# Folding FFN hidden units in pairs on VectorE ahead of the W2 matmuls, in a fused attention and FFN block

### Which function is being tuned?

```python
# x: 4 x 2048 tokens, 512 features, f32
def attention(x):              # per token: 16 heads of 32 attend to one another
    q = x @ Wq + bq
    kv = (x @ Wdown + bdown) @ Wup + bup          # latent of 128
    q, k, v = q[16, 32], kv[16, :32], kv[16, 32:]  # for each token
    # RoPE turns q and k of a token by the same angle
    att = softmax(einsum('bthd,btgd->bthg', q, k) / sqrt(32))
    return einsum('bthg,btgd->bthd', att, v).reshape(B, T, 512) @ Wout + bout

def ffn(x):                    # M = 64 units, INNER = 16 each
    s = x @ Win + bin_                            # b t 64
    h = relu(s[..., None] * W1 + b1)              # b t 64 16
    g = einsum('btmh,mh->btm', h, W2) + b2        # b t 64
    return g @ Wout + bout

x = x + attention(layernorm(x))
x = x + ffn(layernorm(x))
```

### What does the change do?

The relu of a unit weighted by W2 is `sign(W2) * relu(s * W1 * |W2| + b1 * |W2|)`. GpSimd works out the signs and sizes of W2 once and multiplies W1 and b1 by the sizes. After ScalarE's 8 ReLU tiles, VectorE adds tile n, times the product of the two signs, to tile n+4 (4 instructions of 128 x 256), and TensorE sums the 4 folded tiles with 4 diagonal matrices of signs: 8 products for each block where there were 16.

The order of stages changes on several engines. TensorE has the two halves of the attention's output product in a row, then the sums over hidden units, the next block's transposes, the head outputs, and the FFN output last; the waits of the next step's scores stand ahead of the last matmul of the FFN output. VectorE turns q's second tile before k, folds the hidden units before it turns v, takes the LayerNorm statistics of each tile right after its sum, and has no copy (`wait_copy`) between statistics and aggregation. ScalarE makes the high part of the FFN input's transposes before the exponentials, the latent's high part between them, and the high part of `g` after the next block's normalisation.

```diff
+            def w2_signs_and_sizes():
+                nc.gpsimd.tensor_scalar(w2_sign[:, :], w2_col[:, :], 0.0, 2.0, ALU.is_ge, ALU.mult).then_inc(w2_sides, 1)
...
             def relus(b, half):
+                if half == 0:
+                    wait_block(act, g_done, TILES, b - 1)
+                    wait_block(act, s_ready, 1, b)
-                for n in range(HALF_I):
+                for n in (2 * half, 2 * half + PAIRED, 2 * half + 1, 2 * half + 1 + PAIRED):
                     last = nc.scalar.activation(h_ffn[:, n, :], s_ffn[:, :], ACT.Relu,
                                                 bias=b1_col[:, n:n + 1], scale=w1_col[:, n:n + 1])
-                    if n % (HALF_I // 2) == HALF_I // 2 - 1:
-                        last.then_inc(h_ready, 1)
+                last.then_inc(h_ready, 1)
...
-                wait_block(dve, bn_done, TILES, b)
-                nc.vector.tensor_copy(wait_copy[:, :, :], stats[:, :, 0:2])
...
+            def fold_hidden(b):
+                for half in range(2):
+                    wait_half(h_ready, b, half)
+                    for n in (2 * half, 2 * half + 1):
+                        last = nc.vector.scalar_tensor_tensor(out=h_ffn[:, PAIRED + n, :], in0=h_ffn[:, n, :],
+                                                              scalar=w2_signs[:, n:n + 1], in1=h_ffn[:, PAIRED + n, :],
+                                                              op0=ALU.mult, op1=ALU.add)
+                    last.then_inc(h_folded, 1)
...
@@ VectorE, step(s, par)
+                if live(s):
+                    turn(s, q_done, q_col, BANK_S, q_turned, [0])
                 if live(s - 2):
                     split_lo(s - 2, oT_hi, oT[HI], oT[LO], oT_split, BANK_OT)
-                if live(s):
-                    turn(s, q_done, q_col, BANK_S, q_turned, [0])
                 if live(s - 1):
                     turn_probs(s - 1)
                 if live(s):
+                    turn(s, q_done, q_col, BANK_S, q_turned, [1])
                     turn(s, k_done, k_col, BANK_XT, k_turned)
-                    turn(s, q_done, q_col, BANK_S, q_turned, [1])
                 if live(s - 1):
                     turn_v_rows(s - 1)
+                if live(s - 3):
+                    fold_hidden(s - 3)
                 if live(s):
                     turn_v(s)
-                if live(s - 3):
-                    g_low(s - 3)
                 if live(s - 2):
                     add_x1(s - 2, par)
+                if live(s - 3):
+                    g_low(s - 3, s)
                 if live(s - 2):
-                    ln2_stats(s - 2)
+                    ln2_aggregate(s - 2)
...
@@ TensorE
-                for n in range(HALF_I):
-                    if n % (HALF_I // 2) == 0:
-                        wait_half(h_ready, b, n // (HALF_I // 2))
+                for n in range(PAIRED):
+                    if n % 2 == 0:
+                        wait_half(h_folded, b, n // 2)
                     for t in range(TILES):
-                        last = nc.tensor.matmul(ps[M * t:M * t + M, BANK_OT + t, 0:P], w2_diag[:, n, :],
-                                                h_ffn[:, n, P * t:P * t + P], start=(n == 0), stop=(n == HALF_I - 1))
+                        last = nc.tensor.matmul(ps[M * t:M * t + M, BANK_OT + t, 0:P], sign_diag[:, n, :],
+                                                h_ffn[:, PAIRED + n, P * t:P * t + P], start=(n == 0), stop=(n == PAIRED - 1))
...
@@ TensorE, step(s, par)
                 if live(s - 2):
                     out_product(s - 2, 0, (s_centered, TILES, s - 1))
+                    out_product(s - 2, 1, (s_centered, TILES, s - 1))
                 if live(s - 3):
                     hidden_sums(s - 3, (oT_split, 2, s - 2))
-                if live(s - 2):
-                    out_product(s - 2, 1, (s_centered, TILES, s - 1))
                 if live(s + 1):
                     xT_transposes(s + 1)
+                if live(s - 1):
+                    head_outputs(s - 1)
                 if live(s - 3):
-                    ffn_output(s - 3, (oT_split, 2, s - 2))
-                if live(s - 1):
-                    head_outputs(s - 1)
+                    ffn_output(s - 3, (lambda: scores_waits(s)) if live(s) else None, (oT_split, 2, s - 2))
```

More of the change, by code:

```diff
@@ L55 @@
 HALF_I = INNER // 2
+PAIRED = HALF_I // 2
 SCALE = float(DH) ** -0.5
@@ L96, in preln_block @@
         w2_col = sb("w2_col", [P, HALF_I])
+        w2_sign = sb("w2_sign", [P, HALF_I])
+        w2_signs = sb("w2_signs", [P, PAIRED])
+        w2_size = sb("w2_size", [P, HALF_I])
         fold = sb("fold", [P, M])
-        w2_diag = sb("w2_diag", [P, HALF_I, M])
+        sign_diag = sb("sign_diag", [P, PAIRED, M])
         b2_col = sb("b2_col", [P, 1])
@@ L115, in preln_block @@
         square_sum = sb("square_sum", [P, TILES])
-        wait_copy = sb("wait_copy", [P, TILES, 2])
         shift1 = sb("shift1", [P, TILES])
@@ L205, in preln_block @@
         v_ready = sem("v_ready")
-        scores_begun = sem("scores_begun")
         s_done = sem("s_done")
@@ L239, in preln_block @@
         fold_ready = sem("fold_ready")
-        w2_diag_ready = sem("w2_diag_ready")
+        w2_sides = sem("w2_sides")
+        h_folded = sem("h_folded")
         g_done = sem("g_done")
@@ L404, in add_v_bias @@
                 add_bias(b, v_turned, v_col, bv_col, v_ready)
-            def w2_diagonals():
+            def w2_signs_and_sizes():
+                nc.gpsimd.tensor_scalar(w2_sign[:, :], w2_col[:, :], 0.0, 2.0, ALU.is_ge, ALU.mult).then_inc(w2_sides, 1)
                 nc.gpsimd.tensor_tensor(fold[:, :], ident[:, 0:M], ident[:, M:2 * M], ALU.add).then_inc(fold_ready, 1)
+                pool.wait_ge(w2_sides, 1)
+                nc.gpsimd.tensor_tensor(w2_sign[:, :], w2_sign[:, :],
+                                        minus_one[:, 0:1].to_broadcast([P, HALF_I]), ALU.add).then_inc(w2_sides, 1)
+                pool.wait_ge(w2_sides, 2)
+                nc.gpsimd.tensor_tensor(w2_size[:, :], w2_col[:, :], w2_sign[:, :], ALU.mult).then_inc(w2_sides, 1)
+                nc.gpsimd.tensor_tensor(w2_signs[:, :], w2_sign[:, 0:PAIRED], w2_sign[:, PAIRED:HALF_I],
+                                        ALU.mult).then_inc(w2_sides, 1)
+                pool.wait_ge(w2_sides, 3)
+                nc.gpsimd.tensor_tensor(w1_col[:, :], w1_col[:, :], w2_size[:, :], ALU.mult).then_inc(w2_sides, 1)
+                nc.gpsimd.tensor_tensor(b1_col[:, :], b1_col[:, :], w2_size[:, :], ALU.mult).then_inc(w2_sides, 1)
                 pool.wait_ge(fold_ready, 1)
-                nc.gpsimd.tensor_tensor(w2_diag[:, :, :], fold[:, :].unsqueeze(1).to_broadcast([P, HALF_I, M]),
-                                        w2_col[:, :].unsqueeze(2).to_broadcast([P, HALF_I, M]),
-                                        ALU.mult).then_inc(w2_diag_ready, 1)
+                nc.gpsimd.tensor_tensor(sign_diag[:, :, :], fold[:, :].unsqueeze(1).to_broadcast([P, PAIRED, M]),
+                                        w2_sign[:, PAIRED:HALF_I].unsqueeze(2).to_broadcast([P, PAIRED, M]),
+                                        ALU.mult).then_inc(w2_sides, 1)
             def ln1_center(b):
@@ L480, in step @@
                     pool.wait_ge(tables_in, 16 * TABLE_DMAS)
-                    w2_diagonals()
+                    w2_signs_and_sizes()
                 if live(s - 1):
@@ L546, in exps, with relus @@
                 nc.scalar.activation(rows, rows, ACT.Exp, scale=SCALE).then_inc(p_exped, 1)
-            def relus(b):
-                wait_block(act, g_done, TILES, b - 1)
-                wait_block(act, s_ready, 1, b)
-                for n in range(HALF_I):
+            def relus(b, half):
+                if half == 0:
+                    wait_block(act, g_done, TILES, b - 1)
+                    wait_block(act, s_ready, 1, b)
+                for n in (2 * half, 2 * half + PAIRED, 2 * half + 1, 2 * half + 1 + PAIRED):
                     last = nc.scalar.activation(h_ffn[:, n, :], s_ffn[:, :], ACT.Relu,
                                                 bias=b1_col[:, n:n + 1], scale=w1_col[:, n:n + 1])
-                    if n % (HALF_I // 2) == HALF_I // 2 - 1:
-                        last.then_inc(h_ready, 1)
+                last.then_inc(h_ready, 1)
             def ln2_apply(b, par):
@@ L612, in step @@
                     ln2_apply(s - 3, 1 - par)
+                    copy_hi(s - 3, x2T_done, x2T[HI], x2T_hi, BANK_OT)
                 if live(s - 1):
                     exps(s - 1, 0)
-                if live(s - 3):
-                    copy_hi(s - 3, x2T_done, x2T[HI], x2T_hi, BANK_OT)
+                if live(s):
+                    latent_hi(s)
                 if live(s - 1):
@@ L619, in step @@
                 if live(s):
-                    latent_hi(s)
                     latent_v_hi(s)
@@ L626, in step @@
                     act.wait_ge(tables_in, 16 * TABLE_DMAS)
```

(90 more changed lines are left out.)

### Where does the old version spend its time?

The page is one execution under the profiler, slowest core; times in us unless marked ns, Lnnn a source line. Parts: engine busy times, 40 slices in busy tenths (PEclk is TensorE's granted clock), DMA queues, the critical chain, the costliest instruction groups (busy, mean ns, idle before and its releaser), DMA issues.

```text
span 907.0 us, 26620 instructions
## 1 busy us (share of the span) xinstructions
PE 853.2 (94%) x10752; PEld 718.9 (79%) x10752; DVE 758.4 (84%) x1165; ACT 530.7 (59%) x1096; POOL 541.2 (60%) x527
## 2 busy tenths in 40 slices
PE   4888999999999999999999999999999999999755
PEld 3667888788888888888888888888888888888644
DVE  4696888888888899888888988888899888888732
ACT  5634656476565656656565576565656756554443
POOL 3576655557665666666556757665566666566330
PEclk9998999999999999999999999999999999999976
DMA  8332323233322332333133233322332333222201
GB/s 249 101 83 77 102 58 88 82 98 102 104 63 76 104 95 86 97 104 86 53 104 104 81 96 100 104 63 76 104 98 84 96 104 92 55 75 76 66 24 47
DMA packets 36116, 80.65 MB, mean 89 GB/s; under 512 B 13424, under 2 KB 13936, under 8 KB 36080
## 3 DMA queue, kind: packets, MB, share of 16 engines
q1 hardware_dynamic: 36080, 80.13, 29.6%
HBM read 38.16 MB, written 16.78 MB: 61 GB/s over the span
## 4 chain that ended last, share of the span: by engine, by line
PE 90%; DVE 5%; ACT 2%; issue 1%; POOL 1%; DMA 0%; ACTq 0%; POOLq 0%
PE ps L992 21%; PE ps L932 19%; PE ps L879 10%; PE ps L976 9%; PE ps L957 7%; PE ps L1005 6%; PE ps L915 6%; PE ps L901 5%; PE ps L943 5%; PE ps L1017 3%; ACT h_ffn L553 0%; DMA x_tok<-in_L_attn_x_dram 0%; ACT xn L515 0%; DVE k_col L693 0%; ACT x_unread L530 0%
## 5 line engine op out<-in xcount | busy, mean ns | idle before, releaser
L400 POOL TENSOR_TENSOR k_col<-k_col,bk_col 128x1024 f32<-128x1024 f32 x32 | 77.3, 2415 | 116.7 <-DVE k_col L693 116.7
L553 ACT ACTIVATE h_ffn<-s_ffn,b_col,w_col 128x256 f32<-128x256 f32 x256 | 129.7, 589 | 2.9
L595 ACT ACTIVATE g_parts<-ps,b_col 64x128 fp32r<-64x128 f32 x64 | 23.3, 364 | 158.8 <-PE ps L957 158.0
L434 POOL TENSOR_TENSOR prob<-prob,p_rsum 128x512 f32<-128x512 f32 x64 | 66.8, 1065 | 73.7 <-DVE p_rsum L757 73.7
L515 ACT ACTIVATE out_tok<-x,shift,rstd 128x512 f32<-128x512 f32 x64 | 48.7, 808 | 67.6 <-POOL shift L394 67.6
L782 DVE TENSOR_TENSOR x<-ps,x_res 128x512 f32<-128x512 f32 x64 | 44.2, 691 | 41.2 <-PE ps L992 40.3
L400 POOL TENSOR_TENSOR v_col<-v_col,bv_col 128x1024 f32<-128x1024 f32 x32 | 77.4, 2420 | 0.0
L452 POOL TENSOR_TENSOR x1b<-x,bo_row 128x1024 f32<-128x1024 f32 x32 | 76.9, 2403 | 0.0
L444 POOL TENSOR_TENSOR x_res<-x_res,bo_row 128x1024 f32<-128x1024 f32 x32 | 76.6, 2394 | 0.0
L932 PE MATMUL ps<-wq_hi,xT_hi 128*128 128x512 f32 x256 | 76.2, 420 | 0.0
L400 POOL TENSOR_TENSOR q_col<-q_col,bq_col 128x1024 f32<-128x1024 f32 x32 | 76.1, 2378 | 0.1
(11 more groups left out here) (116 smaller groups left out, 2258.4 us busy)
## 6 DMA issues: line engine op xcount, KB each, us to landing
x_tok<-in_L_attn_x_dram SPq DMA_DIRECT2D x32, 512.0 KB, 4.0
k_diag<-k_col SPq DMA_DIRECT2D x128, 128.0 KB, 2.4
x_res<-in_L_attn_x_dram SPq DMA_DIRECT2D x32, 512.0 KB, 4.9
out_dram<-out_tok SPq DMA_DIRECT2D x32, 512.0 KB, 3.0
p_diag<-pT SPq DMA_DIRECT2D x256, 32.0 KB, 2.0
h_ffn<-in_L_attn_Wq_dram SPq DMA_DIRECT2D x1, 1024.0 KB, 8.7
stage<-in_L_attn_Wout_dram SPq DMA_DIRECT2D x1, 1024.0 KB, 6.6
x1b<-in_L_attn_Wup_dram SPq DMA_DIRECT2D x1, 512.0 KB, 6.0
```

What stands on the lines that cost most here:

```text
L400: nc.gpsimd.tensor_tensor(v, v, bias_col[:, :].unsqueeze(1).to_broadcast([P, TILES * 32, H]), ALU.add).then_inc(ready, 1)
L434: nc.gpsimd.tensor_tensor(prob[:, t], prob[:, t], p_rsum[:, t, :].unsqueeze(2).to_broadcast([P, QUAD * R, H]), ALU.mult).then_inc(p_ready, 1)
L553: last = nc.scalar.activation(h_ffn[:, n, :], s_ffn[:, :], ACT.Relu, bias=b1_col[:, n:n + 1], scale=w1_col[:, n:n + 1])
```

### How long did it take before?

| | |
|---|---|
| measured, median of 3 | 906.88 us |
| profiled execution | 908.86 us, its span 907.0 us |
| PE busy | 853.2 us (94%) |
| PEld (weight loads) busy | 718.9 us (79%) |
| DVE busy | 758.4 us (84%), 1165 instructions |
| ACT busy | 530.7 us (59%) |
| POOL busy | 541.2 us (60%) |
| chain that ended last | PE 90%, DVE 5%, ACT 2% of the span |
| mean granted TensorE clock | 0.976 |

### What was predicted before the run?

TensorE was taken to bound the steady steps, with VectorE almost as tight. A step of about 24.9 us, 1.2 less, saves 36 us over some 30 full steps: 907 - 36 = 871 us, 80% range 862 to 886.

### Faster or slower?

New time over old: 1.035, so slower.

The changed kernel takes 937.73 us (median of 4 runs, 935.41 to 939.95) beside 907.45 us for the kernel before in the same comparison: a ratio of 1.035, 95% interval 1.0326 to 1.0373. It is slower by 30 us. Its profiled execution took 939.95 us, with a span of 938.0 us and a mean granted TensorE clock of 0.979 (0.976 before).

The account below looks back on a forecast made before the run.

Parts of the forecast that it names:

- the length of a fold: On VectorE, each added 128x256 instruction reading SBUF, back to back, was to take 0.35 to 0.44 us, 1.4 to 1.8 in all.
- The folds well ahead of the sums over hidden units: In each step, VectorE's folds were to end well before TensorE's hidden sums, which now stand behind both output products.
- VectorE's work per step: VectorE's busy time was to go from 23.28 to 23.5 to 23.9 us, some 24.2 with small gaps, under TensorE's step.
- TensorE's step: In the steady steps, TensorE sets the pace; its step was to fall from 26.08 us to 24.7 to 24.9 us.
- the term for the gaps: On TensorE, adjoining output products and score waits hidden behind a matmul were to remove 0.2 to 0.4 us of gaps.
- The halved sums over hidden units: On TensorE, 16 matmul instructions in place of 32 were to take about 0.98 us in place of 1.97 us.
- The ramp and the tail: At start and end, with VectorE and ScalarE exposed at a lower clock, folds were to about cancel the shorter sums' gain.
- The way to the other side: VectorE becomes pacemaker, folds well over 0.5 us, late turns delaying TensorE: 26.3 us a step, about 913 us; slower chance 0.04.

### Why was the prediction wrong?

The forecast was 871 us with a range of 862 to 886, from a kernel that takes 907; the change made it 937.7 us, 3.5% slower. The direction and the size both missed.

**Main cause.** The four folds on VectorE (instructions of 128x256 with both inputs in SBUF) were placed where GpSimd adds the biases to k and q, in 2.4 and 2.6 us. A fold did not complete while such an add ran. One fold took 2.61 us and ended 0.28 us after the add on q did. All 58 folds of the trace that met one of these adds ended 0.28 or 0.29 us after it, and the other 70 took at most 0.49 us. Four folds took 5.1 us a step in place of 1.7. That took VectorE's work from 23.9 us a step, which would have fitted under TensorE's 25.2, to 26.9 us, and the mean step came to 27.26 us for 26.14 before. Three runs show it. With the adds on k and q cut to 16 columns and VectorE untouched, a fold took 469 ns for 1327 and the kernel 873.7 us. With the folds moved ahead of the turn of k, which GpSimd waits for, they took 462 ns each and the complete kernel 876.4 us. With one input of each fold read from PSUM, in the same place beside the same adds, they took 1.61 us for four and the kernel 879.1 us. The Trainium skill says the same in "SBUF — State Buffer", section "SBUF: two separate sides": GpSimd and VectorE share one port pair, taken as an exclusive lock for the whole instruction, and VectorE needs it for an instruction with two SBUF inputs beside a GpSimd instruction that reads SBUF. By that rule the trace agrees: two of the four folds ended only after the add beside them had ended, 1.74 and 2.61 us after they began.

**The step that failed: the length of a fold.** The sum for VectorE put a fold at 0.35 to 0.44 us and four at 1.4 to 1.8 us; in place they took 1.33 us in the mean and 5.1 us. The estimate was taken from VectorE instructions of the same kind (443 ns for 128x256, 349 ns for 64x128) with the first input in PSUM. As a length without contention it was nearly right: 456 ns with a PSUM input, 462 to 469 ns with two SBUF inputs and no add beside. But the instructions it came from had only one SBUF input. The prediction did not ask what GpSimd ran at the place where the folds were put.

**The folds well ahead of the sums over hidden units: missed too, as a result.** TensorE's weight loads for these sums waited 0.8 us a step for the folds, and its FFN output waited 1.2 us a step for g. With the folds moved away from the adds, no matmul of the steady steps waited.

**The warning was in the profile.** The small copy between the LayerNorm statistics and their aggregation took 1202 ns for 4 elements per partition, and the prediction only booked the 1.2 us as a saving. That copy started at 501.09 us and ended at 502.29; GpSimd's add on v ran from 499.86 to 502.26 beside it. In 27 of its 32 executions it met that add and ended 0.02 or 0.03 us after it; in the other five it took 170 or 171 ns. It has one SBUF input, so the number of SBUF inputs alone does not say what is held. What else makes an instruction be held was not tested. This is how the two lines stood in the timeline of the kernel before:

```profile
499.86 2.40 POOL L400 TENSOR_TENSOR v_col<-v_col,bv_col 128x1024 f32<-128x1024 f32 x1
...
501.09 1.20 DVE L685 COPY wait_copy<-stats 128x4 f32<-128x4 f32 x1
```

**VectorE's work per step, forecast at 23.5 to 23.9 us: wrong as built (26.9), right without the contention.** With the folds moved it was 23.91 us. The prediction had seen that VectorE was left about half a microsecond of room, so a surprise of 3.4 us a step could only go into the time.

**TensorE's step, forecast at 24.7 to 24.9 us: mechanism right, the term for the gaps too large.** With VectorE out of the way the mean step was 25.2 us. The halved sums over hidden units gave 26.07 - 25.20 = 0.87 us, where 0.98 was forecast. The gaps between stages were to give 0.2 to 0.4 us; with the new order but all 16 products left on TensorE the mean step was 26.07 us for 26.14 before, so they gave 0.07. There was no more to gain: over eight steps of the kernel before the matmuls were busy for 207.46 of 208.00 us. The gaps that the prediction counted, of 0.36 and 0.17 us, stood before weight loads, while the matmuls of the sums over hidden units had no idle time before them. That whole reordered kernel took 901.6 us beside 907.1: the order was no cost, and more than half of its 5.5 us came outside the steady steps (32 times 0.07 is 2.2).

**The ramp and the tail, forecast to cancel: right in the tail, not at the start.** The first seven steps took 178.5 us before, 182.0 us with the change and 170.1 us with the folds moved. From the last block's split of the latent to the end it was 83.1, 83.8 and 82.2 us. The clock of 0.68 that stands for the end of the kernel before is TensorE's alone: two of VectorE's instructions for the low part of g took 0.74 us there and 0.75 us in a full step.

**The way to the other side was named and priced too low.** VectorE as the pacemaker with folds well over 0.5 us was the stated danger, with a time of 913 us; any slower outcome had a chance of 0.04. It came true with folds of 1.33 us, though no cause for such a length was given. The folds' excess of 3.4 us a step, less the 1.3 us of room between VectorE's 23.9 us and TensorE's 25.2, is 2.1 us a step; over 30 steps that is 63 us, and the two placements of the folds differ by 61 us.

### What carries over to other kernels?

Where VectorE has little room under TensorE's step, moving work from TensorE to VectorE pays only if its placement is checked, not its length alone.

### What did the runs show of the hardware?

- GpSimd loses time too. Its add on q, which began while the first fold was still under way, took 2590 ns in the mean beside the folds, 2405 ns in the same place with one input of the folds in PSUM, and 2392 ns with the folds moved away.
- A blocked fold ended 0.28 or 0.29 us after the GpSimd instruction, in all 58 cases, less than the 0.44 us or more of a fold that met none. The 4-element copy, 170 ns alone, ended 0.02 or 0.03 us after it.
- Two kinds of VectorE instruction with one SBUF input kept their length beside the same adds: a fold with its first input in PSUM took 456 ns, and the turn of v's rows took 667 ns beside the add on k and 665 ns with that add cut to 16 columns.
- A gap before a weight load cost nothing while matmuls ran: 0.36 us a step stood before the weight loads of the sums over hidden units, and the matmuls of that line had 0.0 us idle before them.
